# A new order of events and a new split of the low halves between VectorE and GpSimd in a two-layer transformer kernel

**Profile.** How to read it: one execution, slowest core, us unless ns; L and a number is a source line. 1 busy time by engine, 2 the same in 40 slices (tenths; PEclk the granted TensorE clock), 3 DMA queues, 4 the chain that set the end, 5 groups by cost and what they waited for, 6 DMA issues and landing times.

```text
span 465.7 us, 9126 instructions; the slowest of 8 cores (458.9 to 465.7 us)
## 1 busy us (share of the span) xinstructions
PE 418.4 (90%) x3248; PEld 341.4 (73%) x3248; DVE 343.6 (74%) x758; ACT 266.8 (57%) x544; POOL 128.1 (28%) x138
## 2 busy tenths in 40 slices
PE   2989778988589999989999999999999999969995
PEld 1868677865378776569988788887887775659884
DVE  0787988998698888698764677787778895444555
ACT  8434533595246656547565586874567565336661
POOL 2341512022422010132235530015252000345661
PEclk9999957999775999899999999999999998959999
DMA  8778569475743241035887966625532700025761
GB/s 189 208 203 233 150 172 246 108 194 141 167 133 118 48 99 24 2 86 129 219 230 209 213 195 183 177 75 161 141 114 67 202 11 1 4 66 116 200 180 39
DMA packets 32902, 63.47 MB, mean 136 GB/s; under 512 B 4205, under 2 KB 4205, under 8 KB 32859
## 3 DMA queue, kind: packets, MB, share of 16 engines
q1 hardware_dynamic: 32859, 62.90, 51.7%
HBM read 54.74 MB, written 3.53 MB: 125 GB/s over the span
## 4 chain that ended last, share of the span: by engine, by line
PE 58%; DVE 18%; DMA 8%; ACT 5%; issue 4%; POOL 3%; SPq 2%; DVEq 0%; ACTq 0%
PE wk L66 7%; PE wk L68 7%; PE wk L67 7%; PE ps_s L797 6%; PE ps_o L817 5%; PE wk L767 5%; PE ps_o L820 5%; DMA sb_raw<-main 4%; DMA sb_craw<-ctxw 4%; PE wk L702 3%; DVE sb_raw L870 2%; PE ps_s L66 2%; PE ps_s L67 2%; PE ps_s L68 2%; DVE sb_xm L1017 2%
## 5 line engine op out<-in xcount | busy, mean ns | idle before, releaser
L1221 POOL TENSOR_TENSOR sb_w_lo_parts<-sb_raw,sb_w_hi_parts 128x512 fp32r<-128x512 f32 x63 | 83.6, 1339 | 148.1 <-ACT sb_w_hi_parts L1081 148.0
L1081 ACT ACTIVATE sb_w_hi_parts<-sb_raw 128x512 fp32r<-128x512 f32 x112 | 67.6, 628 | 35.6 <-DMA sb_raw<-main 30.3
L1165 ACT ACTIVATE sb_pt<-ps_s 125x448 f32<-125x448 f32 (+1 forms) x128 | 63.6, 542 | 39.4 <-PE ps_s L797 37.7
L996 DVE TENSOR_REDUCE sb_mx<-wk 112x1 f32<-112x376 f32 x128 | 61.5, 542 | 9.6 <-PE wk L767 9.2
L797 PE MATMUL ps_s<-sb_qst,sb_kstc 98*125 98x224 f32 (+1 forms) x256 | 47.3, 296 | 4.0 <-ACT sb_pt L1165 3.2
L797 PEld LDWEIGHTS ps_s<-sb_qst,sb_kstc 98*125 98x125 f32 (+1 forms) x256 | 36.6, 190 | 15.9 <-issue 6.2
L875 DVE TENSOR_TENSOR sb_w_lo_parts<-sb_raw,sb_w_hi_parts 128x512 fp32r<-128x512 f32 x49 | 36.7, 760 | 7.5 <-ACT sb_w_hi_parts L1081 6.7
L1039 DVE TENSOR_TENSOR sb_qst<-sb_xm,sb_qst 128x224 fp32r<-128x224 f32 x32 | 19.5, 610 | 30.3 <-ACT sb_qst L1186 30.3
L870 DVE CUSTOM_DVE_ANT_0 sb_raw<-sb_raw,sb_cond_row 128x512 f32<-128x512 f32 x48 | 36.4, 789 | 4.5 <-DMA sb_raw<-main 4.5
L767 PE MATMUL wk<-sb_kstc,sb_qst 96*112 96x376 f32 x128 | 37.7, 380 | 2.2 <-DVE sb_mx L996 0.7
L820 PE MATMUL ps_o<-sb_pt,sb_ones 125*32 125x224 f32 (+1 forms) x512 | 37.6, 366 | 0.0
(11 more groups left out here) (144 smaller groups left out, 1078.8 us busy)
## 6 DMA issues: line engine op xcount, KB each, us to landing
sb_raw<-main SPq DMA_DIRECT2D x160, 256.0 KB, 4.0
sb_kstc<-sb_srck SPq DMA_DIRECT2D x48, 93.8 KB, 3.3
sb_kstc<-kflat SPq DMA_DIRECT2D x12, 375.0 KB, 6.5
sb_craw<-ctxw SPq DMA_DIRECT2D x16, 256.0 KB, 3.6
kflat<-sb_srck SPq DMA_DIRECT2D x4, 750.0 KB, 5.6
sb_row_bias<-rows SPq DMA_DIRECT2D x4, 224.0 KB, 5.5
sb_ctx_raw<-ctx SPq DMA_DIRECT2D x1, 672.0 KB, 9.4
sb_ctx_raw<-ctx SPq DMA_DIRECT2D x1, 448.0 KB, 7.3
```

Of the source, the lines that this page charges most:

```text
L996: dve.tensor_reduce(mx2[:, u // 4, u // 2 % 2, u % 2:u % 2 + 1], wk[0:TP, b, 0:HALF], AX.X, ALU.max).then_inc(s.max_free, 1)
L1081: act.activation(split_chunk(c)[0], raw[:, i % RAW, :], ACT.Copy).then_inc(s.w_hi, 1)
L1165: act.activation(probs(p, g, c)[:, j, :, :], ps_s[0:kp, nth[e] % 2, 0:2 * N].rearrange("p (a n) -> p a n", a=2), ACT.Exp, scale=SCALE).the ...
L1221: pool.tensor_tensor(lo, raw[:, i % RAW, :], f32(hi), ALU.subtract).then_inc(s.w_lo_pool, 1)
```

**Old kernel.**

| what | value |
|---|---|
| three runs | 467.6, 469.12, 469.47 us; median 469.12 us |
| profiled execution, span of its slowest core | 465.7 us (cores 458.9 to 465.7 us) |
| TensorE busy in it | 418.4 us (90%) |
| VectorE, ScalarE, GpSimd busy | 343.6, 266.8, 128.1 us |
| mean granted TensorE clock, by core | 0.940 to 0.961 |

**Task.**

```python
# layer 0
q, k, v = split(adaln(x, cond) @ qkv_w.T);  x = x + attn(rope(q), rope(k), v) @ sa_out_w.T
q = rope(adaln(x, cond) @ q_w.T); k = rope(context @ k_w.T); v = context @ v_w.T
x = x + attn(q, k, v) @ ca_out_w.T
h = gelu(adaln(x, cond) @ ffn_w1.T + ffn_b1);  x = x + (h @ ffn_w2.T + ffn_b2)
# layer 1
shift_a, scale_a, gate_a, shift_m, scale_m, gate_m = split(silu(c) @ W_mod + b_mod, 6)
q, k, v = split(modulate(ln(x), shift_a, scale_a) @ W_qkv + b_qkv)
x = x + gate_a * (attn(q, k, v) @ W_proj + b_proj)
q_c = ln(x) @ W_qc + b_qc;  k_c, v_c = split(ln(context) @ W_kvc + b_kvc)
x = x + attn(q_c, k_c, v_c) @ W_cproj + b_cproj
h = gelu_tanh(modulate(ln(x), shift_m, scale_m) @ W_mlp1 + b_mlp1);  x = x + gate_m * (h @ W_mlp2 + b_mlp2)
```

**Patch.** Only `ORDER` and `LO_ENGINES` differ. The order has the same events. 70 of the 172 entries of the table change side; GpSimd computes 68 main chunks where it had 63 (of 112), 10 context chunks where it had 7 (of 16), 12 key halves where it had 7 (of 16), 7 input pairs where it had 6 (of 12), and 10 attention outputs as before (of 16).

```diff
 
 
 ORDER = """
-TCXCppXXXXXCCpppppKHKCCHllKnwwwwKCnVVVVwwwwWLxxVwwwVwwffhfhHKHKLfCCwwwwwkkkhHHZkhKmmCkfwtkkwwwmmfKsskmmhfhwCtssktkfwwwwm
-HsswWkwvwmkmmwhhtwatHmmosswkkktkZssmmmmdtaowwssdtsaosssLdaywwwwwodyrrllnnxxwwwwwfhffhkkmmmmwwmmmmmmmwwStmkmmmmwssmmmCtkm
-mmssmmmmssfssmmtmhassmmmhwsskatmmssmmkssmmmaoLsswdmmmmssaamssmmmmsskktmmmmtssmmmmssaoCtssmmmmssassmmmmssasstadossssssass
-ABdssaaoXXdywwwwwywrrllXXXnnXKWxxbKCuwwuwuDwwHuDDDwwwwuwwwuwwwKuuwwDwuDwwuDDDwwwwwwuDWuwwwwwwuDwVuwHDwwLwuKCuwDDDDrrwwwl
-lnnVxxHwwwKHffhhwfwwfkkhkkhfkkhwwwwwmmvmktwmkwwfmhmLtssfmmsskktwfskwwsktgmmmhhssmatkkkktodssmmmamstsoKsstbdaowHHZssdwLww
-VayodywVVrlrnlnxxwVCwfwfhhwKkWkkmmwwmmmHfmmkmmmmftwmmmmmshhKtmsmmsmmssmmmsmmsmwswHZamssmmmmsskLtatmmssmmkmssmmmassotwmms
-sdmmaassmmmmsskkssmmmtmmssmmmasotssmmmmsassmmmmdssasstassssssodassgbssaaodyyrrwwwllnnxxuuuwwwwDDwuwwuwuDwwuDDDDwwwuwuuww
-wuDwDwwuwwDwDuwuwwubDDuDDDrr
+TXCXCXXppXXCCKppppKCCpwHlwHwlKwVVCnnwwKwVwWVxVxLwVwwwfhwHfLfKhfKHCwCkwwwkkwhkHmZfmmCkKHkwhtCKwkmwmkhfmsHswwftwkhtshksfws
+kwHswwmmWwvmktwmhamwwwkssmokktksmmtsmdmaowstZtssdwsassLdaowwywwwodryrllnnxxwwwwwfhwffkkmmmwmmmmmmwhmtmwkSmmmsmmmsmCmtkwm
+smmsmmhsmsmmfssmmasstmksmsmLhatwmmssmkmsmmmaomssmmssmwsassmmmasmksmkmtmmsmmtsmmmssdmoastssmmmCsassmmsmsmaodstasssssasssA
+BssdsaawoXXdwwwwrlrlwyyXnnXXXKWxxKbCwuwuuwuwwwwDDwuHwwwuwuDwwwwuwKDwuwwDDwuwwDwuwDwwDwwwwuwwDHwuuwwWVDuKuCrLDrDwwDwwDlDl
+VnnwxwxHHKwfwhfwwfhkfhkkkwfkwwhkhwmwmvwmkmktwmLmfwtwhsftmmsskwkskstfswghmswsmkmmhatkkkkdtosmsmaomstsmKsstabowdswZHsdwVwH
+LaodwyyVVrrllnnxxwVCwfhwfWwhKkkkwHmmmmkfmwmmmmmmftwmmmmmhshKmtsmmmmsmssmmsmsmHZwsmwsasmmmLsmkstmatmmmskmsmsmmmasosswmdmm
+mssaatsmmmmssksksmmtsmmmmsmmassotssmmmsasmsmmmmsdsastsassssossassgsborsadarydwwllnynxxwwuuuDwwwuwuDwwwuDDDwwuwwuDwwDwwwu
+DwwuuwuwDuDwDwuwuubDwDDDDwrr
 """
 
 
 LO_ENGINES = dict(
-    w="VVVVPVPVPVPPVPVVPVPPVPPPVPPVVPPVPVVPVVPVPVPPVVVVPPPPPPVVPPPVVVPVPVVVPVPPPVPVPPPPVPVPPPVPVPPPVPPPVPPPVPVPVPPPPVVP",
-    cw="PPVVVPPPVPVPVVVV",
-    hc="PPVPVVVPVVVVPVPP",
-    x="PVPVPVPVVVPP",
-    d="VPPPVVPPPPVPVVPP",
+    w="VVVVPVPPPVPPVPVPPPVPPPPPVPVPPPPPVVPVPVPVPVVVPVVPVVPPPPPPPPVPPPPVPPVVVPVPVPPVPPPPPPVPPPVVPPPVPPPPVVPVPPVVVVVPVPPP",
+    cw="VPVVPVPPPPPPPVPV",
+    hc="PVPPPPPPPVVVPPPP",
+    x="PPPPPVPVPVVV",
+    d="VVPVPPPVPPPPVVPP",
 )
```

**Estimate beforehand.** TensorE's queue, and in the first layer what feeds it, was taken as the bound; 2.5 us off waits and 1 us from clock, in sum 3.5 us, gave 469.1 - 3.5 = 465.6 us, 8 times in 10 between 458.5 and 473 us.

**After the run.** Slower: a run takes 5.5% more time than it did.

The kernel became slower: 494.68 us median of 4 runs (493.73 to 498.36) against 469.3 us for the kernel before beside it, a ratio of 1.055 with a 95% interval of 1.050 to 1.060.

A forecast was written before the change was run, and what follows sets the result against it.

The forecast's parts named there:

- the order was priced at nothing: All engines' queues: events of different engines that only swap letters leave each queue unchanged, so much of the order does nothing.
- five main low halves: Moved from VectorE to GpSimd: VectorE loses 3.8 us, GpSimd gains 6.7 us, having 148.0 us idle ahead of that group.
- 10.7 us of TensorE's waits: TensorE's waits on VectorE, 7.4 us for the normalized input and 3.3 us for the maxima; 2.5 us would go.
- The stretch from 60 to 180 us: TensorE busy 104.4 of 120 us here: 15.6 us of idle was taken as room for an order.
- The slow side that the prediction feared: Moved low halves 0.58 us longer on GpSimd; ten exposed matmul waits (5.8 us) give 472.4 us; slower by over 0.5%: 0.24.
- The low clock of 0.88 and 0.83: TensorE from 60 to 180 us: upper bound 6.2 + 8.9 us lost to clock; shorter gaps would return 1 us.

**Why the prediction was wrong.**

The change gave the events of the program a new total order and moved 15 more low-half subtractions from VectorE to GpSimd than back. The forecast was a small gain, 465.6 us with a range of 458.5 to 473 us; 494.68 us was measured.

**The step that failed first: the order was priced at nothing.** The prediction said that swapping letters of events on different engines leaves every queue as it was, and of the rest it counted the low halves that change engine alone. It put nothing for the events that the new order moves past each other within a queue. The main cause of the outcome is this order: with the order alone (two entries of the table differing) the kernel took 506.25 us, with the table alone 477.2 us, against 467.0 us for the kernel before beside both. With the new table throughout, the new order up to the end of layer 0's own attention added 11.2 us, and in layer 0's cross attention alone 7.6 us; together that is the loss of the order in the finished pair (17.5 us), within the few us to which runs from different times agree. The cost is local in the two stages tried: each is long if its own sequence is new, whatever stands ahead of it.

How a sequence costs shows in one pair of waits. In layer 0's cross attention TensorE computes scores twice: once for the row maxima that VectorE takes (matmuls L767, maxima L996), and once for the softmax (L797), for which ScalarE must first have copied the maxima (L1156). Instructions on core 0 (start, duration in us, idle time of the engine before it), first with the table alone, then with the new order in this stage too:

```profile
149.40 0.72 PE L767 MATMUL wk<-sb_kstc,sb_qst 96*112 96x376 f32 x3
...
149.80 2.37 DVE L996 TENSOR_REDUCE sb_mx<-wk 112x1 f32<-112x376 f32 x5 [0.47 <-PE wk L767]
149.96 0.59 PE L797 MATMUL ps_s<-sb_qst,sb_kstc 98*125 98x224 f32 x4
```

```profile
149.69 0.39 PE L767 MATMUL wk<-sb_kstc,sb_qst 96*112 96x376 f32 x1
...
150.96 0.76 PE L797 MATMUL ps_s<-sb_qst,sb_kstc 98*125 98x224 f32 x2 [0.88 <-ACT sb_qst L1156]
...
151.52 0.83 PE L767 MATMUL wk<-sb_kstc,sb_qst 96*112 96x376 f32 x2
...
152.07 2.03 DVE L996 TENSOR_REDUCE sb_mx<-wk 112x1 f32<-112x376 f32 x4 [1.40 <-PE wk L767]
```

With the new order the softmax's matmuls stand ahead of the next two matmuls for the maxima. TensorE waits 0.88 us for ScalarE there, and VectorE, which needs those two, waits 1.40 us where it had waited 0.47 us.

Not every move costs. In the same stage the low half of the second query group (L969) stood ahead of the row maxima in VectorE's queue; the new order puts it behind nine of them. With the table alone, then with the new order in this stage too, with the selecting matmuls (L702) that read it:

```profile
138.12 0.38 DVE L969 TENSOR_TENSOR sb_src<-sb_fa,sb_src 128x224 fp32r<-128x224 f32 x1
138.42 3.73 DVE L996 TENSOR_REDUCE sb_mx<-wk 112x1 f32<-112x376 f32 x8
...
144.05 1.03 PE L702 MATMUL wk<-sb_src,sb_selector 128*96 128x224 f32 x4
```

```profile
138.74 3.74 DVE L996 TENSOR_REDUCE sb_mx<-wk 112x1 f32<-112x376 f32 x8
...
143.06 0.54 DVE L996 TENSOR_REDUCE sb_mx<-wk 112x1 f32<-112x376 f32 x1
143.51 0.38 DVE L969 TENSOR_TENSOR sb_src<-sb_fa,sb_src 128x224 fp32r<-128x224 f32 x1
...
143.98 1.03 PE L702 MATMUL wk<-sb_src,sb_selector 128*96 128x224 f32 x4
```

The low half comes 5.39 us later, and the matmuls that read it begin no later, at 143.98 against 144.05 us: other work stands ahead of them in TensorE's queue either way.

The stage's loss adds up in steps. Measured from its start on core 0, the new order is 2.7 us behind at the first group's reciprocal (L1017), 3.9 us at the second and at the fourth, and 6.3 us at the end. No single engine is the loss either: with TensorE alone in the new sequence this stage took 100.2 us, with all but TensorE in it 98.4 us, with all 96.8 us, with none 90.9 us. Which of the many moves cost most is open, and so is how much of it goes through the PSUM banks, which the order hands out too.

**The second step that failed: a shorter list of work on VectorE was taken for a shorter queue.** The prediction took five main low halves off VectorE at 0.760 us each, 3.8 us, and counted 2.5 us off 10.7 us of TensorE's waits for it. These waits became 11.2 us. VectorE's busy time rose from 343.6 to 353.6 us with 15 instructions fewer. On cores 0 to 3 (medians) it was 341.0 us before, 346.7 us with the table alone, 353.5 us with the order alone and 353.7 us with both: the table lengthens VectorE's work although it takes instructions away, and the order lengthens it more. The table alone made the kernel 2.3% slower. VectorE's instructions with two inputs in SBUF stretch while GpSimd computes, and the order decides which of them run beside it. The two engines on core 1 of the kernel after (start, duration in us), VectorE and then GpSimd:

```profile
57.58 0.53 DVE L980 TENSOR_TENSOR sb_fca<-wk,sb_cos 128x374 f32<-128x374 f32 x1
...
58.66 0.55 DVE L985 TENSOR_TENSOR sb_gate<-sb_gate,sb_sin 128x374 f32<-128x374 f32 x1
59.24 1.50 DVE L987 TENSOR_TENSOR sb_fca<-sb_fca,sb_gate 128x374 f32<-128x374 f32 x1
60.66 1.45 DVE L969 TENSOR_TENSOR sb_src<-sb_fa,sb_src 128x224 fp32r<-128x224 f32 x1
62.21 0.39 DVE L958 TENSOR_TENSOR sb_fa<-wk,sb_cos 128x224 f32<-128x224 f32 x1
```

```profile
57.37 2.97 POOL L1226 TENSOR_TENSOR sb_cw_lo_parts<-sb_craw,sb_cw_hi_parts 128x512 fp32r<-128x512 f32 x2
60.29 4.32 POOL L1221 TENSOR_TENSOR sb_w_lo_parts<-sb_raw,sb_w_hi_parts 128x512 fp32r<-128x512 f32 x3
```

L987 takes 1.50 us here and L969 1.45 us, while L985, of the same shape as L987 and begun as one GpSimd subtraction was ending, takes 0.55 us; L980 and L958, with one input in PSUM (`wk`), keep their 0.53 and 0.39 us. All instances on cores 0 to 3 of this kernel bear it out: 64 of L969 with no GpSimd instruction beside them took at most 0.394 us, 32 beside one took 1.18 us on average; L958 took at most 0.393 us either way. The Trainium skill's page "SBUF — State Buffer", section "SBUF: two separate sides", states that a VectorE operation with two SBUF inputs and a GpSimd operation that reads SBUF share one pair of ports, which one of them holds for a whole instruction; this trace agrees. The mean of L969 on the slowest core rose from 433 ns before to 590 ns with the table alone, 527 ns with the order alone and 651 ns in the kernel after.

**What held.** The stretch from 60 to 180 us was named as the place where an order acts, and the work that fills it is where most of the time went: 21.2 of 28.0 us lie ahead of layer 0's feed-forward. That place came out as a loss, not as the gain that was forecast. The slow side that the prediction feared, ten low halves on GpSimd that a matmul waits for (5.8 us, 472.4 us in all), is only a small part: TensorE's waits that are put down to GpSimd rose from 4.1 us before to 5.1 us with the table alone and 6.7 us in the kernel after (cores 0 to 3, medians). In the new order the new table even takes 11.6 us off (506.25 to 494.68 us).

**What was read as room.** The low clock of 0.88 and 0.83 in these stretches was taken as time that shorter gaps would give back. With dummy matmuls in six gaps of the kernel after, the time at half clock fell by 24 us on cores 0 to 3, and their spans by 3.2 us; the kernel's time, 496.5 us, did not fall. A likely reason, not shown by itself, is that TensorE waits for other engines in these stages and at full clock waits longer.

**What to carry to other kernels.**

Where several engines walk one total order, price a new order by each queue: for every stage, ask which instruction now stands in front of one that another engine waits for, and how long it is. An order and a split of work between engines belong together; neither can be judged in the other's absence, here by some 20 us (the table costs 10 us in one order and gives 11.6 us in the other). Work moved to GpSimd is not simply off VectorE, as long as VectorE's other instructions read two inputs from SBUF. And an instruction that moves far back in a queue need not cost anything: what counts is whether its reader comes later.

**What was not expected of the hardware.**

Beside one GpSimd subtraction a VectorE instruction with two SBUF inputs took up to 1.1 us longer (0.38 to 1.45 us), far more than the 0.58 us by which that subtraction is slower on GpSimd than on VectorE (1.339 against 0.760 us). And keeping TensorE's clock up by dummy matmuls worked as such (0.85 to 0.98 in the stretch from 43 to 136 us on core 0) and was still worth 3.2 us on cores 0 to 3, where 24 us of half-clock time went away, and nothing in the kernel's time.
